# Gate and up weights loaded and quantised ahead of the second x chunk, in a two-layer attention and FFN kernel

## What was changed

The gate and up weights (one tile of 768 columns) are loaded in SyncE's queue right behind the first half of x chunk 0; x chunks 2 and 3 follow them there, and the two halves of the rotary tables change queues. VectorE takes their block maxima, scales and inverses as one operation each right behind the moments of chunk 0, then normalises chunk 0, and only then takes the statistics of chunk 1. Both multiplies by the scales are on GpSimd for all 768 columns; the first stands ahead of the reciprocal deviation of chunk 1, the second ahead of the rotary sine of chunk 1. ScalarE's raise and VectorE's two rounding steps are one operation of 768 columns each, and stand earlier in their programs. The maxima, scale and inverse of the down weights stay on VectorE, a little earlier against the rotary products.

```diff
--- before.py
+++ after.py
@@ -195,9 +195,9 @@
         q_done, q_prod, qr_ready = sem("q_done"), sem("q_prod"), sem("qr_ready")
         k_done, k_copied, kc_ready, ks_ready = sem("k_done"), sem("k_copied"), sem("kc_ready"), sem("ks_ready")
         xq_ready, xqT_done, xqT_copied = sem("xq_ready"), sem("xqT_done"), sem("xqT_copied")
-        wgate_quant, wguT_done, wguT_copied = sem("wgate_quant"), sem("wguT_done"), sem("wguT_copied")
-        xq_scaled, xq_abs, wgate_mult, wgate_abs = sem("xq_scaled"), sem("xq_abs"), sem("wgate_mult"), sem("wgate_abs")
-        wup_inv, wup_mult, wup_abs, wup_rounded, wup_quant = (sem(f"wup_{n}") for n in ("inv", "mult", "abs", "rounded", "quant"))
+        wguT_done, wguT_copied = sem("wguT_done"), sem("wguT_copied")
+        xq_scaled, xq_abs = sem("xq_scaled"), sem("xq_abs")
+        wgu_inv, wgu_mult, wgu_abs, wgu_rounded, wgu_quant = (sem(f"wgu_{n}") for n in ("inv", "mult", "abs", "rounded", "quant"))
         wd_inv, wd_mult, wd_abs, wd_rounded, wd_quant = (sem(f"wd_{n}") for n in ("inv", "mult", "abs", "rounded", "quant"))
         h_scaled, h_abs = sem("h_scaled"), sem("h_abs")
         wdT_done, wdT_copied = sem("wdT_done"), sem("wdT_copied")
@@ -237,10 +237,11 @@
         @block.sync
         def _(sp):
             sp.dma_start(X[0:64, 0:2, :, :], x[0:64, 0:2, :, :]).then_inc(x_in[0], 16)
-            sp.dma_start(X[:, 4:6, :, :], x[:, 4:6, :, :]).then_inc(x_in[2], 16)
             sp.dma_start(WGU_ALL[:, :].rearrange("p (n c k) -> p n c k", n=2, c=3), w_gate_up).then_inc(wgu_in, 16)
-            sp.dma_start(ROPE[:, :, 0:HALF], rope[:, :, 0:HALF]).then_inc(rope_in[0], 16)
+            for n in (2, 3):
+                sp.dma_start(X[:, 2 * n:2 * n + 2, :, :], x[:, 2 * n:2 * n + 2, :, :]).then_inc(x_in[n], 16)
             sp.dma_start(WD[:, :], w_down).then_inc(wd_in, 16)
+            sp.dma_start(ROPE[:, :, HALF:SEQ], rope[:, :, HALF:SEQ]).then_inc(rope_in[1], 16)
             sp.dma_start(WB[:, :], w_qkvb).then_inc(wb_in, 16)
             sp.dma_start(W1[:, :].rearrange("p (e f) -> p e f", e=EXPERTS), w1.rearrange("e d f -> d e f")).then_inc(w1_in, 16)
             sp.dma_start(ROWS[:, :], rows).then_inc(rows_in, 16)
@@ -273,10 +274,6 @@
                 pool.wait_ge(var_ready, n + 1)
                 gp.tensor_tensor(rstd[:, cols], ve[:, cols], minus_half[:, :], ALU.pow).then_inc(rstd_ready, 1)
 
-            for n in range(CHUNKS):
-                chunk_rstd(n)
-
-
             def fp4_scaled(w, q, b, inv_ready, mult):
                 pool.wait_ge(inv_ready, 1)
                 blocked = w.rearrange("p (n k) -> p n k", k=BLK)
@@ -289,8 +286,12 @@
                 gp.tensor_tensor(blocked, blocked, q[1][:, b].unsqueeze(2).broadcast_to([P, b.stop - b.start, BLK]),
                                  ALU.mult).then_inc(done, 1)
 
-            up, bu, bd = WGU_ALL[:, 3 * D:6 * D], slice(3 * D // BLK, 6 * D // BLK), slice(0, FF0 // BLK)
-
+            bgu, bd = slice(0, 6 * D // BLK), slice(0, FF0 // BLK)
+
+            chunk_rstd(0)
+            fp4_scaled(WGU_ALL[:, :], q_w, bgu, wgu_inv, wgu_mult)
+            for n in range(1, CHUNKS):
+                chunk_rstd(n)
             pool.wait_ge(q_prod, 1)
             gp.tensor_tensor(QR[:, 0, :, :], QP[:, 0, 0, :, :], QP[:, 0, 1, :, :], ALU.add).then_inc(qr_ready, 1)
             pool.wait_ge(q_prod, 3)
@@ -305,9 +306,8 @@
                                  ALU.mult).then_inc(ks_ready, 1)
 
             sine(0)
-            fp4_scaled(up, q_w, bu, wup_inv, wup_mult)
+            fp4_rescaled(WGU_ALL[:, :], q_w, bgu, wgu_rounded, wgu_quant)
             sine(1)
-            fp4_rescaled(up, q_w, bu, wup_rounded, wup_quant)
 
             fp4_scaled(WD[:, :], q_d, bd, wd_inv, wd_mult)
             fp4_rescaled(WD[:, :], q_d, bd, wd_rounded, wd_quant)
@@ -364,10 +364,9 @@
         def _(act):
             sc = nc.scalar
             act.dma_start(X[64:P, 0:2, :, :], x[64:P, 0:2, :, :]).then_inc(x_in_act, 16)
-            for n in (1, 3):
-                act.dma_start(X[:, 2 * n:2 * n + 2, :, :], x[:, 2 * n:2 * n + 2, :, :]).then_inc(x_in[n], 16)
+            act.dma_start(X[:, 2:4, :, :], x[:, 2:4, :, :]).then_inc(x_in[1], 16)
             act.dma_start(WA[:, :, :], w_attn0).then_inc(wa_in, 16)
-            act.dma_start(ROPE[:, :, HALF:SEQ], rope[:, :, HALF:SEQ]).then_inc(rope_in[1], 16)
+            act.dma_start(ROPE[:, :, 0:HALF], rope[:, :, 0:HALF]).then_inc(rope_in[0], 16)
             act.wait_ge(const_ready, 1)
             sc.activation(table[:, :], minus_half[:, 0:1], ACT.Exp)
 
@@ -393,6 +392,7 @@
 
             normalise(0)
             copy_xnT(0)
+            raised(q_w, WGU_ALL[:, :], slice(0, 6 * D), wgu_mult, 1, wgu_abs)
             normalise(1)
             raised(q_x, xq[:, :], slice(0, SEQS * D), xq_scaled, 1, xq_abs)
             copy_xnT(1)
@@ -401,9 +401,7 @@
             copy_xnT(2)
             copy_keys(1)
             normalise(3)
-            raised(q_w, WGU_ALL[:, 3 * D:6 * D], slice(3 * D, 6 * D), wup_mult, 1, wup_abs)
             copy_xnT(3)
-            raised(q_w, WGU_ALL[:, 0:3 * D], slice(0, 3 * D), wgate_mult, 1, wgate_abs)
             act.wait_ge(wvo_done, 1)
             sc.activation(WVO[:, :], YY[:, 896:1024], ACT.Copy).then_inc(wvo_ready, 1)
             act.wait_ge(xqT_done, 1)
@@ -594,8 +592,13 @@
                 return v.scalar_tensor_tensor(a, q[3][:, e], RAISE, a, ALU.max, ALU.subtract)
 
             moments(0, statistics(0))
+            bgu, egu = slice(0, 6 * D // BLK), slice(0, 6 * D)
+            dve.wait_ge(wgu_in, 16)
+            link(block_max(q_w, WGU_ALL[:, :], bgu))
+            link(block_scale(q_w, bgu))
+            block_inverse(q_w, bgu).then_inc(wgu_inv, 1)
+            normalise(0)
             moments(1, statistics(1))
-            normalise(0)
 
 
             own, a = XN[:, 0, :, :].rearrange("p t d -> p (t d)"), xq[:, :]
@@ -627,8 +630,8 @@
 
 
 
-            gate, up = WGU_ALL[:, 0:3 * D], WGU_ALL[:, 3 * D:6 * D]
-            bg, bu, eg, eu = (slice(0, 3 * D // BLK), slice(3 * D // BLK, 6 * D // BLK), slice(0, 3 * D), slice(3 * D, 6 * D))
+            dve.wait_ge(wgu_abs, 1)
+            ku = mark(round_on(q_w, WGU_ALL[:, :], egu))
 
 
             dve.wait_ge(q_done, 1)
@@ -642,17 +645,10 @@
             normalise(3)
             need(k)
             k = mark(round_off(q_x, a, e))
-            dve.wait_ge(wgu_in, 16)
-            ku = mark(block_max(q_w, up, bu))
+            need(ku)
+            round_off(q_w, WGU_ALL[:, :], egu).then_inc(wgu_rounded, 1)
             need(k)
             times(q_x, 1, a, a, b).then_inc(xq_ready, 1)
-            need(ku)
-            ku = mark(block_scale(q_w, bu))
-            kg = mark(block_max(q_w, gate, bg))
-            need(ku)
-            block_inverse(q_w, bu).then_inc(wup_inv, 1)
-            need(kg)
-            kg = mark(block_scale(q_w, bg))
 
 
             def chunk(n):
@@ -670,29 +666,15 @@
             def sine(n):
                 of_chunk(n, by_seq(K_SLOTS[n]), 1, KS)
 
-            cosine(0)
-            need(kg)
-            kg = mark(block_inverse(q_w, bg))
-            need(kg)
-            times(q_w, 2, gate, gate, bg).then_inc(wgate_mult, 1)
-            cosine(1)
-            dve.wait_ge(wup_abs, 1)
-            ku = mark(round_on(q_w, up, eu))
             dve.wait_ge(wd_in, 16)
             bw = slice(0, FF0 // BLK)
             kd = mark(block_max(q_d, WD[:, :], bw))
-            need(ku)
-            round_off(q_w, up, eu).then_inc(wup_rounded, 1)
+            cosine(0)
             need(kd)
             kd = mark(block_scale(q_d, bw))
-            dve.wait_ge(wgate_abs, 1)
-            kg = mark(round_on(q_w, gate, eg))
-            need(kg)
-            kg = mark(round_off(q_w, gate, eg))
+            cosine(1)
             need(kd)
             block_inverse(q_d, bw).then_inc(wd_inv, 1)
-            need(kg)
-            times(q_w, 1, gate, gate, bg).then_inc(wgate_quant, 1)
             cosine(2)
             sine(2)
             cosine(3)
@@ -1078,7 +1060,7 @@
                 mm(S_SLOTS[t][:, h * 512:h * 512 + 512], QR[:, 1, t, :], KS[:, t, cols], start=False, stop=True).then_inc(scores_done, 1)
 
             def transpose_gate_up(n):
-                pe.wait_ge((wgate_quant, wup_quant)[n], 1)
+                pe.wait_ge(wgu_quant, 1)
                 for c in range(3):
                     w = min(P, FF0 - c * P)
                     last = tr(YY[:, n * 512 + c * P:n * 512 + c * P + w], WGU[0:w, n, c, :], ident[0:w, 0:w])
```

## The program it belongs to

```python
x = L0_attn_x                                    # (2, 1024, 128) float32
xn = layernorm(x)
s = attention0(xn, wq, wk, wv, wo)               # one head of 128, rotary q and k, softmax over all 1024 keys
g = silu(ffn0(xn, w_gate, w_up, w_down))         # see below
x = x + s * g
xn = layernorm(x)
s = fast_weight_attention(xn, ...)               # 16 heads of 64
g = silu(moe(xn, ...))                           # 4 experts, top 2, 512 wide
return x + s * g

def fp4_quant_dequant(x):                        # blocks of 16 along the last dim
    xb = x.reshape(shape[:-1] + (shape[-1] // 16, 16))
    scale = jnp.maximum(jnp.max(jnp.abs(xb), -1, keepdims=True) / 6.0, 1e-12)
    xn = xb / scale
    q = GRID[searchsorted(MID, jnp.abs(xn))] * jnp.sign(xn) * scale
    return q.reshape(shape)

def ffn0(x, w_gate, w_up, w_down):               # I = 352, every product of two fp4-quantised operands
    h = silu(fp4_linear(x, w_gate)) * fp4_linear(x, w_up)
    return fp4_linear(h, w_down)
```

## Where the time went without the edit

| | |
|---|---|
| time, median of 3 runs | 94.01 us (92.91 to 94.67) |
| profiled execution, its own time | 93.34 us |
| span in the profile, slowest core | 91.5 us (cores: 88.1 to 91.5) |
| VectorE (DVE) busy | 71.4 us, 78% |
| TensorE matmul (PE) busy | 69.7 us, 76% |
| ScalarE (ACT) busy | 43.0 us, 47% |
| GpSimd (POOL) busy | 31.0 us, 34% |
| the chain that ended last | DVE 39%, PE 34%, DMA 10%, ACT 5%, POOL 4% |
| granted TensorE clock, mean | 0.922 of full speed |

### Profiler output for the unedited kernel

How to read it: one execution, slowest core, us unless ns; L and a number is a source line. 1 busy time by engine, 2 the same in 40 slices (tenths; PEclk the granted TensorE clock), 3 DMA queues, 4 the chain that set the end, 5 groups by cost and what they waited for, 6 DMA issues and landing times.

```text
span 91.5 us, 1096 instructions; the slowest of 8 cores (88.1 to 91.5 us)
## 1 busy us (share of the span) xinstructions
PE 69.7 (76%) x337; PEld 48.7 (53%) x337; DVE 71.4 (78%) x196; ACT 43.0 (47%) x93; POOL 31.0 (34%) x36
## 2 busy tenths in 40 slices
PE   3960046986878999899829969953999999999900
PEld 3950025463242555499616334422559899999900
DVE  0014299899999999795850699999999999999581
ACT  0150038058960522988314689894237555703200
POOL 4004041596916130000030200953499700311190
PEclk9999555579999999999999999999589999999998
DMA  0898999999993000000000000000000000000001
GB/s 8 193 153 220 303 286 397 362 298 297 295 306 124 0 0 0 0 11 0 0 0 0 0 0 0 0 0 0 0 0 7 0 0 4 0 0 0 0 0 57
DMA packets 3501, 7.60 MB, mean 83 GB/s; under 512 B 420, under 2 KB 936, under 8 KB 3368
## 3 DMA queue, kind: packets, MB, share of 16 engines
q1 hardware_dynamic: 2712, 5.97, 20.6%
q10 hardware_dynamic: 784, 1.57, 7.3%
HBM read 7.41 MB, written 0.13 MB: 82 GB/s over the span
## 4 chain that ended last, share of the span: by engine, by line
DVE 39%; PE 34%; DMA 10%; ACT 5%; POOL 4%; issue 3%; ACTq 1%; POOLq 1%; DVEq 0%
DMA X<-in_x 10%; PE R L1193 7%; PE YY L1207 6%; PE HH L1152 6%; DVE KCS L664 5%; DVE ls L852 2%; PE R L1207 2%; DVE smax L703 2%; PE R L1232 2%; PE R L1115 2%; DVE st L549 2%; DVE WGU L594 2%; ACT PRT L424 2%; PE YY L1134 1%; POOL rstd L318 1%
## 5 line engine op out<-in xcount | busy, mean ns | idle before, releaser
L549 DVE BATCH_NORM_STATS2 st<-X 128x6 f32<-128x128 f32 x16 | 3.5, 277 | 9.4 <-DMA X<-in_x 9.4
L1193 PE MATMUL R<-x1T,W 128*128 128x256 f32 x32 | 9.9, 401 | 0.2 <-ACT hT L511 0.2
L1043 PE MATMUL R<-ident,XN_ROPE 128*128 128x128 f32 x16 | 4.4, 369 | 6.8 <-DVE XN_ROPE L572 6.6
L274 POOL TENSOR_TENSOR rstd<-ve,minus_half 128x4 f32<-128x4 f32 x4 | 4.3, 1066 | 12.8 <-DVE ve L564 12.8
L1043 PEld LDWEIGHTS R<-ident,XN_ROPE 128*128 128x128 f32 x16 | 2.7, 175 | 10.4 <-DVE XN_ROPE L572 7.4
L378 ACT ACTIVATE XN_ROPE<-X,nmr,rstd 128x128 f32<-128x128 f32 x12 | 5.0, 486 | 6.7 <-DVE nmr L569 6.7
L1152 PE MATMUL HH<-WB,x1T 128*128 128x512 f32 x8 | 5.4, 794 | 2.9 <-DVE KCS L820 2.6
L1193 PEld LDWEIGHTS R<-x1T,W 128*128 128x128 f32 x32 | 5.7, 205 | 3.1 <-issue 2.3
L318 POOL TENSOR_TENSOR rstd<-ve,minus_half 128x1 f32<-128x1 f32 x2 | 1.3, 669 | 17.0 <-DVE ve L780 17.0
L511 ACT ACTIVATE hT<-R,B 128x256 f32<-128x256 f32 x8 | 3.7, 471 | 6.4 <-PE R L1193 5.6
L323 POOL TENSOR_TENSOR PRT<-KCS 128x1024 f32<-128x1024 f32 x2 | 4.7, 2368 | 4.4 <-DVE KCS L820 4.4
(11 more groups left out here) (249 smaller groups left out, 195.3 us busy)
## 6 DMA issues: line engine op xcount, KB each, us to landing
WB<-in_w_qkvb SPq DMA_DIRECT2D x1, 1546.0 KB, 17.1
W<-in_w SPq DMA_DIRECT2D x1, 1024.0 KB, 19.0
X<-in_x ACTq DMA_DIRECT2D x2, 256.0 KB, 9.3
XN_ROPE<-in_rope SPq DMA_DIRECT2D x1, 512.0 KB, 12.8
XN_ROPE<-in_rope ACTq DMA_DIRECT2D x1, 512.0 KB, 16.1
WO<-in_w_o SPq DMA_DIRECT2D x1, 512.0 KB, 18.8
WGU<-in_w_gate_up SPq DMA_DIRECT2D x1, 384.0 KB, 9.0
WA<-in_w_attn ACTq DMA_DIRECT2D x1, 384.0 KB, 11.8
```

What stands on the lines that cost most here:

```text
L274: gp.tensor_tensor(rstd[:, cols], ve[:, cols], minus_half[:, :], ALU.pow).then_inc(rstd_ready, 1)
L549: return v.bn_stats(st[:, col, :], X[:, col // 2, col % 2, :])
L1043: last = tr(XT_SLOTS[n][:, (2 * t + i) * P:(2 * t + i + 1) * P], XN[:, 2 * n + i, t, :], ident[:, :])
L1193: mm(H[f % 2][:, 0:2 * P], W1[:, f * P:(f + 1) * P], x1T[:, :, :].rearrange("p t k -> p (t k)"), start=True, stop=True).then_inc(mlp1_done, 1)
```

## Measured

The kernel now needs 5.3% more time.

The changed kernel takes 98.28 us (median of 4 runs, 97.37 to 100.16), the kernel before 93.78 us (4 runs, one more than in the table above). The ratio is 1.0528, 95% interval 1.0463 to 1.0593: 4.5 us slower. The profiled execution took 98.12 us, with a span of 96.3 us on the slowest core. Medians here are over all runs of a kernel, while ratios compare only runs in the faster of two states that every kernel on 8 cores shows, so a ratio can differ from the quotient of two medians.

What follows compares the result with a forecast made beforehand. VectorE was taken to bound the kernel up to about 31 us, TensorE taking over from 26.8 us. Earlier Q and K (1.3) plus removed waits (0.6) gave 1.9 us off 94.0: 92.1 us predicted, range 90.5 to 94.4.

Steps and rivals of the forecast that it cites:

- VectorE, up to 4 us ahead, would hold nothing any more: VectorE, relieved of some 3.5 to 4 us behind its hole, no longer holds anything at the scores.
- the sum: 1.3 us from earlier Q and K plus 0.6 us from waits between scores: 1.9 us off 94.0.
- The hold between GpSimd and VectorE: GpSimd and VectorE hold each other up, delaying chunk 0's normalising and chunk 1's rstd and sine: 96.0 us.
- the way to the slower side: Strongest slower case: GpSimd and VectorE hold each other up, rotary tables land late; 96.0 us; slower by over 2%, 0.15.
- The clock: TensorE's first Q product, waiting for chunk 0's copied transposes at 14.68 us, runs at the low granted clock; no size given.
- Q and K of chunk 0, and with them the scores, would start 1.3 us earlier: Chunk 0 normalised about 2 us earlier starts Q and K some 1.3 us earlier; ScalarE's copies and the scores follow.
- The hole of 2.93 us ahead of x chunk 1: VectorE idles 2.93 us until 10.9 us; gate and up maxima, scales, inverses and chunk 0's normalising fill it.
- The wait for the gate weights: The 0.44 us wait between scores and a smaller one ahead of it go: about 0.6 us.
- The GpSimd multiply: GpSimd's multiply takes 1.24 us for 384 columns, so 768 cost up to 2.5 us, twice.

## Review

### Why the prediction was wrong

The main cause of the 4.5 us: the first score matmul needs the rotary cosine of chunk 1, and the change delays it. By the medians of the eight cores it ends at 28.0 us instead of 23.6, and the scores start 0.1 us behind it on every core, at 28.1 instead of 24.9. TensorE, which had the keys ready, stands for 2.0 to 2.6 us, and on seven of the eight cores its granted clock then falls (to 5 and 6 tenths of full speed on the slowest one), so that the scores take 11.9 us instead of 10.6 (averages). With the two cosines put ahead of the second rounding step and of the down weights' maxima, and the sine of chunk 1 ahead of GpSimd's second multiply, the kernel took 94.23 us against 98.28, with every other part of the change in it; the kernel before took 94.25 on that chip.

- **That VectorE, up to 4 us ahead, would hold nothing any more** is the step that failed: its cosine, which the scores need, came 4.4 us later (medians). The maxima, inverses and multiplies did leave the stretch. But the sum counted only what was taken out of VectorE and not what was put ahead of the cosine: two rounding steps of 768 columns (0.95 us, and 1.48 with a hold), chunk 1's statistics and moments (1.4 us from 11.96 us), which now come behind chunk 0's tiles, the wait of 0.53 us for chunk 1's rstd, and the down maxima and scale. From the tiles of chunk 0 to the end of the cosine of chunk 1, VectorE took 13.55 us on the slowest core before and 17.68 after.
- **The hold between GpSimd and VectorE** was named as the way to the slower side, and it is real. With both multiplies of 768 columns cut to 16 columns, the stretch was 2.3 of the 4.1 us shorter and the kernel took 93.81 us; the other 1.8 us are VectorE's own order and holds by the rotary sines. It was given too small a weight (15% for slower, 96.0 us), and without the fall of the clock behind it.
- **The clock** was left out of the sum for the scores, without a reason. Nine transposes of the identity, which nothing reads, put into the gap took the kernel from 98.56 to 95.82 us on one chip (to 97.12 on another chip, against the 98.28 of the changed kernel measured apart from it), while the scores kept their late start. By the length of the stage (10.1 us on every core against 11.9 on average), the gap cost about 1.8 us more behind it.
- **That Q and K of chunk 0, and with them the scores, would start 1.3 us earlier** was read from one core. The hole of 2.93 us ahead of x chunk 1 was that of the slowest core; over the cores it was 4.24, 0, 2.93, 0.65, 3.45, 0, 0.23 and 2.88 us. After the change VectorE waits for gate and up instead, 0 to 3.2 us. By the medians it starts on chunk 0's tiles at 10.3 us instead of 10.4, and with the tiles held by GpSimd's multiply (1.77 us instead of 0.60) the first Q product starts 0.5 us later and the keys of chunk 3 are done 0.8 us later. The slowest core of each profile hides this: there the matmuls for the keys of chunk 3 start at 24.17 us instead of 25.64.
- **The wait for the gate weights** (0.44 us) went, as forecast, on the five cores that had it; at full clock the stage would take 10.1 us instead of 10.8 (medians).
- **The GpSimd multiply** was priced at up to 2.5 us for 768 columns and took 1.54: the 1.24 us for 384 had a wait for VectorE's cosine in it (22.44 to 23.11 us in the profile before).
- **The loads** did no harm that matters: the kernel before with the new order of the loads took 93.96 us against 94.25, ratio 1.0082 (1.0009 to 1.0155), and on the slowest core of the changed kernel VectorE took the Q products without a wait for the rotary table.

VectorE is held in full, not slowed: beside GpSimd's sine from 25.61 to 27.32 us, the scale of 22 columns took from 26.12 to 27.35, where it takes 0.17 us alone. The Trainium skill's page "SBUF — State Buffer", section "Who interferes with whom", calls the pair of ports between the two an exclusive lock, taken by a VectorE instruction in a 2-port mode, or with two SBUF inputs beside a GpSimd one that reads SBUF; it says of a reduction on trn2 that it never contends. The trace agrees in both: the multiply of xq, with two SBUF inputs of 256 columns, took 1.48 us beside GpSimd's sine and 0.48 before the change, and the maxima of the down weights, a reduction, ran beside GpSimd's second multiply in 0.51 us.

Why the version with the cosines first is not faster than the kernel before is shown only in part: its scores start at 25.6 us against 24.9, with chunk 0's tiles held for 1.77 us and chunk 1's statistics behind them, and the keys of chunk 3 are done 0.5 us later (25.3 against 24.8). A version that undoes that as well was not tried.

### What to carry to other kernels

Work moved into a hole of one engine has to be followed to the next product that another engine waits for: list what now stands ahead of that product in program order, not only what left the engine. Between two engines that hold each other up, price an operation by its own length plus what may be left of the one running on the other, and put the product that TensorE needs first. A gap ahead of a dense matmul stage can cost its length and then the clock, as it did here. And a hole seen on the slowest core should be checked on all cores before it is filled.

### What the runs showed that was not expected

- When VectorE can start on the loaded data differs by several us between cores of one execution: its wait for x chunk 1 before the change was 0 to 4.24 us, and it began on chunk 0's tiles at 8.75 to 12.35 us before the change, and at 9.84 to 11.91 after.
- After gaps of 1.96 to 2.56 us the clock fell on 7 of 8 cores, and stayed up on the core with 1.97. With the gap cut to 0.5 us ahead of the extra transposes and 0.8 us behind them (slowest core), it fell on none. With both GpSimd multiplies of the weights cut to 16 columns it fell on the two cores with gaps of 1.46 and 1.48 us and on none of the six with 0.82 to 1.19.
- GpSimd's power on 4 columns takes 1.0 us and holds nothing: before the change the two tiles of chunk 0 took 0.60 us beside it (12.35 to 12.95 us, GpSimd from 12.45 to 13.57), and after it VectorE's first rounding of 768 columns, with two SBUF inputs, took 0.95 us beside another (18.78 to 19.73 us, GpSimd from 18.61 to 19.72); the second took 1.48 beside GpSimd's sine.
